# Attention kernel: negative maxima as two more rows of the queries' tile, zeroing and one weight split moved to VectorE

### What does this kernel compute?

```python
# LN is a layer norm without weights; ctx is 256 x 192; mask is all ones here
def xattn0(x, ctx, mask):                      # 16 heads of 16 channels
    q, k, v = heads(x @ Wq), heads(ctx @ Wk), heads(ctx @ Wv)
    s = einsum('bhid,bhjd->bhij', q, k) * 16 ** -0.5
    s = where(mask, s, -max_float)
    return merge(softmax(s, -1) @ v) @ Wo

def soft_moe(x):                               # 8 experts of 128 slots, hidden 1024
    xn, sn = rmsnorm(x) * gamma, rmsnorm(slots) * gamma_s
    logits = einsum('bnd,esd->bnes', xn, sn)
    dispatch, combine = softmax over n, softmax over (e, s)
    eo = gelu(slots_in @ w1 + b1) @ w2 + b2    # slots_in = dispatch-weighted xn
    return combine @ eo

def xattn1(x, ctx):                            # 16 heads of 64 channels
    return merge(softmax(q @ k.T * 64 ** -0.5, -1) @ v) @ w_out + b_out

def token_shift_ffn(x):
    return sigmoid(xr @ W_r.T) * (relu(xk @ W_k.T) ** 2 @ W_v.T)

x = x + xattn0(LN(x), ctx, mask)
x = x + soft_moe(LN(x))
x = x + xattn1(LN(x), ctx)
x = x + token_shift_ffn(LN(x))           # xr, xk: mixes with the token before
```

### Which lines change?

The negative maxima of a pair of heads are transposed into two rows that the queries' tile had free (rows 0 and 1 for the high parts, 32 and 33 for the low), and the keys' tile holds ones in the rows of its head. So the product of keys and queries adds the maxima itself, and the two selector products of each head, their tiles and the zeroing of one are gone; the maxima of a group take four transposes instead of two. The 16-channel blocks are laid around the four rows by the `rows` table. For the odd heads the ones come by two transfers from a row that GpSimd fills; for the even heads the mask product brings them. VectorE zeroes the keys' tile at its start, where GpSimd did it. The low part of the second half of the second attention's query weights (`wq1`) is taken by VectorE after its layer norm, where GpSimd took it beside the end of the experts; GpSimd's zeroing of `v1_lo` and its split of `wo` wait accordingly. The cut parts of the diff are the declarations of semaphores and counts of `w1_lo` lowered by one.

```diff
--- before.py
+++ after.py
@@ -115,6 +115,7 @@
     GH = H // GR
     OG = 2
     RH = 2 * HD0
+    LO_ROWS = 32
     HR = P // 2
     M = E * S
     PAIRS = E // 2
@@ -203,8 +204,6 @@
         slot_bn = x1[:, 1, 64:64 + 6 * E].rearrange("p (e i) -> p e i", i=6)
         slot_mv = x1[:, 1, 128:128 + 2 * E].rearrange("p (e i) -> p e i", i=2)
         sum_inv = xn[0:HR, 0, :]
-        maxT = prob_hi[:, :, 0, :]
-        head_row = prob_lo[:, 0, :, :].rearrange("p a (b n) -> p (a b) n", b=2)
         mask_row = prob_lo[:, 1, 0, :]
         mask_rows = prob_lo[:, 1, 1, 0:P]
         place.close()
...
@@ -523,6 +521,7 @@
             pe.wait_ge(g_lo, lo_of(whole))
             if kind == "k":
                 pe.wait_ge(mask_made, 1)
+                pe.wait_ge(mask_zero, 2)
             if j % 2 == 0:
                 pe.wait_ge(rows_made, 4)
             else:
@@ -548,14 +547,16 @@
 
             dst = pe_task_begin(pe, f"m{g}")
             pe.wait_ge(max_ready, GH * g + GH)
-            for t in range(NT):
-                last = nc.tensor.transpose(dst[0:GH, t * P:t * P + P], head_max[:, t, GH * g:GH * g + GH], ident[:, :])
+            for pair in range(GH // 2):
+                h0 = GH * g + 2 * pair
+                for t in range(NT):
+                    last = nc.tensor.transpose(halves(dst)[0:2, pair, t * P:t * P + P], head_max[:, t, h0:h0 + 2], ident[:, :])
             last.then_inc(g_ready, 1)
 
         def pe_scores0(pe, n):
 
             if n % GH == 0:
-                pe.wait_ge(kpad_zero, 2)
+                pe.wait_ge(kpad_ones, 32)
                 pe.wait_ge(g_hi, hi_of(f"q{n // GH}"))
                 pe.wait_ge(g_lo, lo_of(f"k{n // GH}"))
             at_least(pe, max_ready, n - 1)
@@ -567,16 +568,14 @@
         def pe_shifted0(pe, n):
 
             if n % GH == 0:
-                pe.wait_ge(head_row_made, 1)
                 pe.wait_ge(g_lo, lo_of(f"m{n // GH}"))
             if n < 2:
                 pe.wait_ge(g_lo, lo_of(("k3", "k2")[n]))
                 pe.wait_ge(g_hi, hi_of(("k3", "k2")[n]))
             at_least(pe, exp_ready, n - 1)
             for t in range(NT):
-                last = products(halves(bank(T0 + n % 2))[:, t, :], [
-                    (head_row[:, n % GH, :], maxT[:, n // GH % 2, :]),
-                    (k_pad[:, n, t * P:t * P + P], q_rows[:, n // 2, :])])
+                last = nc.tensor.matmul(halves(bank(T0 + n % 2))[:, t, :], k_pad[:, n, t * P:t * P + P],
+                                        q_rows[:, n // 2, :], start=True, stop=True)
             last.then_inc(st_ready, 1)
 
         def pe_heads0(pe, n):
@@ -826,8 +825,7 @@
                 pe.wait_ge(q1_lo, 2 * (1, 3)[j - 2])
             if j == 0:
                 pe.wait_ge(x2_made, 1)
-                pe.wait_ge(wq_lo, 1)
-                pe.wait_ge(w1_lo, 1)
+                pe.wait_ge(wq_lo, 2)
                 pe.wait_ge(g_lo, lo_of("zT"))
             for i in range(2):
                 cols = slice((2 * j + i) * P, (2 * j + i + 1) * P)
...
@@ -961,10 +959,7 @@
                 return
             elif name[0] == "m":
                 g = int(name[1])
-                act.wait_ge(maxT_zero, 1)
-                if g >= 2:
-                    act.wait_ge(st_ready, GH * (g - 1))
-                nc.scalar.activation(maxT[0:GH, g % 2, :], src[0:GH, 0:N], ACT.Copy).then_inc(g_hi, 1)
+                nc.scalar.activation(q_rows[0:2, 2 * g:2 * g + 2, :], halves(src)[0:2, :, :], ACT.Copy).then_inc(g_hi, 1)
                 return
             elif name[0] == "k" and name[1] != "p":
                 j = int(name[1])
@@ -1031,8 +1026,8 @@
 
             full, hi, _ = split_of(name)
             if name[:2] == "wf":
-                act.wait_ge(w1_lo, 2)
-                act.wait_ge(wq_lo, 1)
+                act.wait_ge(w1_lo, 1)
+                act.wait_ge(wq_lo, 2)
                 act.wait_ge(ring_loaded[slot_of(RAW_F)][0], 16 * uses(RAW_F))
             else:
                 act.wait_ge(ring_loaded[slot_of(RAW_QO)]["qo".index(name[1])], 16 * uses(RAW_QO))
@@ -1204,8 +1199,8 @@
                 last = dve_lo(qk_c[:, kind, 1, i, :], halves(src)[:, 0, :], qk_c[:, kind, 0, i, :])
             elif name[0] == "m":
                 g = int(name[1])
-                last = nc.vector.tensor_tensor(maxT[32:32 + GH, g % 2, :], src[0:GH, 0:N], maxT[0:GH, g % 2, :].bitcast(F32),
-                                               ALU.subtract)
+                pairs = slice(2 * g, 2 * g + 2)
+                last = dve_lo(q_rows[LO_ROWS:LO_ROWS + 2, pairs, :], halves(src)[0:2, :, :], q_rows[0:2, pairs, :])
             elif name[0] == "k" and name[1] != "p":
                 j = int(name[1])
                 last = nc.vector.tensor_copy(k_pad[HR:P, 4 * j + 1:4 * j + 4:2, :], halves(src)[HR:P, :, :])
@@ -1273,6 +1268,9 @@
                                     ALU.mult).then_inc(o0_ready, 1)
 
         def dve_attention0(dve):
+            for i in range(2):
+                r = slice(HR - HR * i, P - HR * i)
+                nc.vector.memset(k_pad[r, i:H:2, :].bitcast(F32), 0.0).then_inc(kpad_zero, 1)
             dve.wait_ge(x_loaded, 16)
             dve_layernorm(dve, x_norm, x_in, xn, HD0 ** -0.5).then_inc(xn_made, 1)
             dve.wait_ge(mask_loaded, 16)
@@ -1358,9 +1356,9 @@
                 if j == 1:
                     dve_unit_lo(dve, U_SLOT + 3)
 
-        def dve_wq0_lo(dve):
-            full, hi, lo = split_of("wq0")
-            dve.wait_ge(w1_hi, SPLITS.index("wq0") + 1)
+        def dve_wq_lo(dve, name):
+            full, hi, lo = split_of(name)
+            dve.wait_ge(w1_hi, SPLITS.index(name) + 1)
             dve_lo(lo, full, hi).then_inc(wq_lo, 1)
 
         def dve_experts(dve):
@@ -1393,7 +1391,7 @@
                 if e + 1 < E:
                     w2_lo_of(e + 1, 0)
                 else:
-                    dve_wq0_lo(dve)
+                    dve_wq_lo(dve, "wq0")
                 dve.wait_ge(eo_part, e + 1)
                 dve.wait_ge(b2_loaded[e % 2], 16 * (e // 2 + 1))
                 at_least(dve, eo_lo_made, e - 1)
@@ -1414,6 +1412,7 @@
             last.then_inc(x2_made, 1)
             dve.wait_ge(x2_made, 1)
             dve_layernorm(dve, x2_norm, x2, xn, HD1 ** -0.5).then_inc(xn_made, 1)
+            dve_wq_lo(dve, "wq1")
             for name in ("zT", "vp0", "vp1", "vp2"):
                 dve_task_lo(dve, name)
             dve_q1_lo(dve, 0)
...
@@ -1520,11 +1519,9 @@
             nc.gpsimd.memset(ones[:, :], 1.0).then_inc(ones_made, 1)
             nc.gpsimd.memset(rows[:, :, :, :].rearrange("p i a n -> p (i a n)").bitcast(F32), 0.0).then_inc(rows_zero, 1)
             nc.gpsimd.memset(mask_row.bitcast(F32), 0.0).then_inc(mask_zero, 1)
-            for i in range(2):
-                r = slice(HR - HR * i, P - HR * i)
-                at_least(pool, mask_zero if i == 0 else kpad_zero, 1)
-                nc.gpsimd.memset(k_pad[r, i:H:2, :].bitcast(F32), 0.0).then_inc(kpad_zero, 1)
-            pool.wait_ge(kpad_zero, 2)
+            pool.wait_ge(mask_zero, 1)
+            nc.gpsimd.memset(mask_row[32:33, :].bitcast(F32), 1.0).then_inc(mask_zero, 1)
+            pool.wait_ge(mask_zero, 2)
             pool.wait_ge(xn_made, 1)
             pool.wait_ge(rows_loaded, 16)
             for i in range(2, 4):
@@ -1532,13 +1529,10 @@
                 at_least(pool, rows2_made, i - 2)
                 nc.gpsimd.tensor_copy(rows[r, i, :, :].rearrange("p a n -> p (a n)"), rows_raw[r, 0:4 * P]).then_inc(rows2_made, 1)
             pool.wait_ge(rows2_made, 2)
-            nc.gpsimd.memset(maxT.bitcast(F32), 0.0).then_inc(maxT_zero, 1)
             nc.gpsimd.memset(v_pad[:, :, :, :].rearrange("p t h w -> p (t h w)"), 0.0).then_inc(consts_made, 1)
             pool.wait_ge(consts_made, 3)
             for t in range(NT):
                 nc.gpsimd.memset(v_pad[:, t, :, HR:HR + HD0], 1.0).then_inc(vpad_zero, 1)
-            nc.gpsimd.tensor_tensor(head_row, ident[:, 0:GH].unsqueeze(2).to_broadcast([P, GH, P]),
-                                    ident[:, 32:32 + GH].unsqueeze(2).to_broadcast([P, GH, P]), ALU.add).then_inc(head_row_made, 1)
             pool.wait_ge(slotsT_loaded, 16)
             pool.wait_ge(small_loaded, 80)
             for c in range(DT):
@@ -1574,10 +1568,9 @@
 
             pool.wait_ge(w2_lo, 2 * E)
             pool_k_both(pool, 1)
-            pool_split1(pool, "wq1")
-            pool.wait_ge(eo_part, E)
+            pool.wait_ge(eo_last, 1)
             nc.gpsimd.memset(v1_lo[:, :, :, 1, :].bitcast(F32), 0.0).then_inc(v1_lo_zero, 1)
-            pool.wait_ge(xn_made, 2)
+            pool.wait_ge(wq_lo, 2)
             pool_split1(pool, "wo")
             pool.wait_ge(x2_made, 1)
             nc.gpsimd.tensor_tensor(x2_bias[:, :, :], x2[:, :, :], b_out[:, :].unsqueeze(1).to_broadcast([P, NT, D]),
@@ -1609,6 +1602,11 @@
             sp.dma_start(x_in[:, :, :], a["x"].rearrange("(t p) d -> p t d", p=P)).then_inc(x_loaded, 16)
```

(22 more changed lines are left out.)

### Where does the old version spend its time?

How to read it: one execution, slowest core, us unless ns; L and a number is a source line. 1 busy time by engine, 2 the same in 40 slices (tenths; PEclk the granted TensorE clock), 3 DMA queues, 4 the chain that set the end, 5 groups by cost and what they waited for, 6 DMA issues and landing times.

```text
span 210.5 us, 3931 instructions; the slowest of 8 cores (207.5 to 210.5 us)
## 1 busy us (share of the span) xinstructions
PE 190.5 (91%) x1382; PEld 174.9 (83%) x1382; DVE 151.9 (72%) x319; ACT 128.8 (61%) x310; POOL 82.4 (39%) x78
## 2 busy tenths in 40 slices
PE   7998899998977699999999999959978799999983
PEld 7988799997866599999999999834667798998973
DVE  0627948888757976899986786966497859764783
ACT  2344744832249679972876776762468989855081
POOL 8492090390023500084333307662816467750000
PEclk9999999999999999999999999976999999999999
DMA  5563899915580006989999999999900000000001
GB/s 112 162 218 77 218 237 406 378 76 50 171 230 0 0 3 195 246 263 187 258 207 318 297 290 269 266 220 235 232 23 2 5 0 0 3 0 0 3 0 50
DMA packets 11492, 31.08 MB, mean 148 GB/s; under 512 B 2386, under 2 KB 8082, under 8 KB 8722
## 3 DMA queue, kind: packets, MB, share of 16 engines
q1 hardware_dynamic: 8018, 26.84, 44.4%
q0 software_dynamic: 2560, 3.15, 11.8%
q10 hardware_dynamic: 896, 0.85, 1.5%
HBM read 26.38 MB, written 0.26 MB: 127 GB/s over the span
## 4 chain that ended last, share of the span: by engine, by line
PE 65%; DVE 16%; issue 7%; ACT 6%; DMA 4%; POOL 1%; DVEq 0%; ACTq 0%; POOLq 0%
PE bank L481 26%; PE bank L780 7%; PE bank L594 7%; PE bank L502 6%; PE bank L669 4%; DMA b_sb<-in_b 4%; PE bank L878 3%; ACT ex L389 3%; DVE prob_lo L413 2%; PE bank L378 2%; PE bank L798 2%; PE bank L617 2%; PE bank L563 2%; PE bank L712 2%; DVE eo_s L413 1%
## 5 line engine op out<-in xcount | busy, mean ns | idle before, releaser
L425 POOL TENSOR_TENSOR ex<-ex,row_inv 128x512 f32<-128x512 f32 x20 | 21.3, 1067 | 23.1 <-DVE row_inv L410 23.0
L481 PE MATMUL bank<-slots_sb,ring 128*128 128x128 f32 x256 | 30.0, 275 | 0.0
L481 PEld LDWEIGHTS bank<-slots_sb,ring 128*128 128x128 f32 x256 | 29.3, 192 | 0.0
L780 PE MATMUL bank<-w_s,h_s 128*128 128x256 f32 x192 | 24.9, 286 | 0.6 <-issue 0.6
L416 POOL TENSOR_TENSOR eo_s<-eo_raw,eo_s 128x256 fp32r<-128x256 f32 x7 | 8.3, 1185 | 41.1 <-ACT eo_s L1114 41.1
L780 PEld LDWEIGHTS bank<-w_s,h_s 128*128 128x128 f32 x192 | 23.5, 191 | 1.0 <-issue 1.0
L1103 ACT ACTIVATE ex<-bank,b_sb 128x128 f32<-128x128 f32 x64 | 18.0, 384 | 5.4 <-PE bank L481 5.4
L413 DVE TENSOR_TENSOR w_s<-ring,w_s 128x1024 fp32r<-128x1024 f32 x16 | 19.5, 1219 | 0.5 <-ACT w_s L1054 0.5
L1054 ACT ACTIVATE w_s<-ring 128x1024 fp32r<-128x1024 f32 x16 | 16.9, 1065 | 2.5 <-PE bank L780 2.2
L389 ACT ACTIVATE ex<-bank,neg_max 128x256 f32<-128x256 f32 x32 | 14.9, 474 | 4.0 <-DVE neg_max L404 3.7
L378 PE MATMUL bank<-ident,ex 128*128 128x128 f32 x80 | 12.3, 276 | 4.2 <-DVE prob_lo L413 2.4
(11 more groups left out here) (230 smaller groups left out, 508.9 us busy)
## 6 DMA issues: line engine op xcount, KB each, us to landing
ring<-in_w SPq DMA_DIRECT2D x16, 1024.0 KB, 10.9
k_both<-k POOLq DMA_DIRECT2D x8, 256.0 KB, 10.1
k_low<-k SPq DMA_DIRECT2D x8, 256.0 KB, 10.4
kv_raw<-in_w_kv SPq DMA_DIRECT2D x2, 768.0 KB, 14.3
sT_raw<-in_slotsT SPq DMA_DIRECT2D x1, 1024.0 KB, 6.9
slot_raw<-in_slots SPq DMA_DIRECT2D x1, 1024.0 KB, 16.9
b_sb<-in_b POOLq DMA_DIRECT2D x8, 128.0 KB, 8.8
ring<-in_w_q SPq DMA_DIRECT2D x1, 1024.0 KB, 15.8
```

The costliest lines, as they stand in the source:

```text
L425: nc.gpsimd.tensor_tensor(ex[:, u % 4, :, :], ex[:, u % 4, :, :], row_inv[:, u % 4, :].unsqueeze(2).to_broadcast([P, 2, N]), ALU.mult).the ...
L481: last = nc.tensor.matmul(dst, l, r, start=i == 0, stop=i == len(prods) - 1)
L780: last = nc.tensor.matmul(bank(O0 + e % 2)[:, 0:D], l, r, start=hc == 0 and i == 0, stop=hc == HT - 1 and i == 2)
```

### How long did it take before?

| | |
|---|---|
| time, median of 3 | 212.16 us (212.15 to 212.48) |
| profiled execution, its own time | 212.31 us |
| its span, slowest core | 210.5 us |
| spans of cores 0 to 7, us | 207.5, 208.6, 210.5, 209.1, 209.1, 208.3, 209.7, 210.5 |
| granted clock of cores 0 to 7 | 0.998, 0.998, 0.984, 0.990, 0.990, 0.998, 0.992, 0.984 |
| busy share of the span (core 7) | TensorE 91%, VectorE 72%, ScalarE 61%, GpSimd 39% |
| chain that ended last, by engine | TensorE 65%, VectorE 16%, issue 7%, ScalarE 6%, DMA 4%, GpSimd 1% |
| input x landed, VectorE starts | 6.34 us |
| GpSimd zeroes the keys' tile | 3.66 us, from 3.68 us |
| first scores on TensorE | 16.33 us |

### What did the forecast say?

It took TensorE to bound the first attention, and VectorE's low part, slow beside GpSimd's split, to hold TensorE at the experts' end. 212.2 - 2.4 - 2.4 - 1.5 = 205.9 us, range 204.0 to 208.0 us.

### Did it help?

About level: a run takes 0.47% less time than it did.

| | before | after |
|---|---|---|
| time, median of 20 runs | 212.28 us | 211.5 us (209.73 to 214.18) |
| ratio of after to before | | 0.9953, 95% interval 0.9933 to 0.9973 |
| span of the profiled execution, slowest core | 210.5 us | 208.6 us |
| span of its fastest core | 207.5 us | 204.5 us |

What follows compares the result with a forecast made beforehand.

Steps and rivals of the forecast that it cites:

- second and third gains: End of the experts: 2.4 us from VectorE's low part without GpSimd's split beside it; 1.5 us from the clock holding.
- first attention's term: First attention: 32 selector products dropped (3.8 us), eight transposes added (0.9 us), wait for wider maxima (0.5 us); net 2.4 us.
- second term: End of the experts: moving GpSimd's weight split to VectorE, hidden behind the layer norm, shortens VectorE's last low part; 2.4 us.
- clock term: End of the experts: with TensorE's wait gone the clock holds on all cores; up to 1.9 us, counted as 1.5 us.
- the zeroing on VectorE is free: Kernel start: zeroing moves to VectorE, which idles until the input lands at 6.3 us; no time counted.
- the ones land in time: Before the first attention: the rows of ones land before the first scores at 16.3 us; no time counted.
- The forecast's rival: Ones' transfers queue behind zeroing and input loads, first scores start 8 us late, 213.5 us; slower was given 0.03.

### Why was the prediction wrong?

The forecast was 205.9 us, 6.3 us less than before, as a sum of three gains: 2.4 us in the first attention, 2.4 us at the end of the experts, 1.5 us from a clock that would hold. The measured change was about 1 us, so 5.3 us are missing.

**The main cause: the second attention waits for a copy of the keys' low part (SyncE's transfer `k_low<-k` within the chip's memory), and that copy did not move with the rest.** The forecast's second and third gains did arise ahead of it: the experts' last low part took 0.43 us instead of 2.83, the clock no longer fell there, and on core 7 the transposes of the second layer norm started 5.1 us earlier (142.94 instead of 148.08 us). Then TensorE stood still for 2.56 us until the copy had landed, and the second attention's first product started at 150.72 instead of 153.28 us. Five of the eight cores waited so, for 1.3 to 2.7 us. The three that did not wait ended at 204.5 to 205.2 us, the other five at 207.2 to 208.6. The metric is the slowest core, so what three cores gained counted for nothing. The proof: with nothing but the copy issued 5 us earlier the changed kernel took 209.04 us (0.986 of before, where the change alone is at 0.9953), 2.0 us less by these ratios, though on three cores the first product was still 0.4 to 2.7 us late. With also a 768 KB load moved behind the copies it took 208.69 us, and no core of the profiled execution waited. That is 2.0 to 2.6 us of the missing 5.3; about as much, 2.1 us, is missing in the first attention.

**The step that failed** is that the forecast took an earlier layer norm for an earlier second attention. It followed the end of the experts up to the layer norm and the weight split behind it, but did not ask what else the first product of the second attention needs. Before, the copy landed in time on all cores but one (0.64 us of wait there), so the page of core 7 showed no wait for it. The last piece of its first half had landed there at 149.98 us, 3.3 us ahead of the product. After, it landed at 150.47 us, where the product was due at about 148.2 us, 5.2 us behind the transposes as on the cores that did not wait. Two readings of the profile before gave the hint: the copy was issued at 134 us behind a wait for VectorE's low part of the expert weights, which it does not need, and the 16 DMA engines were busy without a gap from 134 to 151 us (4.00 MB at 235 GB/s on core 7). It is the same after, again on core 7 (busy tenths and GB/s in slices, then the queues):

```profile
DMA  9999999999999999999999999999999999999999
...
DMA packets 3779, 3.70 MB, mean 218 GB/s; under 512 B 222, under 2 KB 3770, under 8 KB 3777
```

Two copies of the keys share that time, one issued by SyncE and one by GpSimd; the packets of SyncE's queue took 63.2% of the 16 engines' time and those of GpSimd's 84.7%. The Trainium skill, page "DMA: Bandwidth & Descriptors", section "Issuing engines are not separate DMA queues", says that transfers of all issuing engines run on the same 16 engines and interleave; the trace agrees, as the two shares add up to more than the whole, and pieces of 256 KB take a median of 9.9 us to land from SyncE and 10.5 us from GpSimd in the same stretch.

**The first attention's term was mis-sized: 0.3 us instead of 2.4.** The forecast took all the time that TensorE saves there as gain. TensorE's work shrank as counted (0.23 us instead of 0.48 per head, 0.45 instead of 0.22 us of transposes per group). But TensorE was the bound by little: with less to do it comes to wait for VectorE. TensorE's busy time of core 7 between 26 and 50 us fell from 23.92 to 22.99 of 24 us, and at the end VectorE's program has eleven small steps (the norm of the experts' slots) ahead of the last reciprocal. Moving these steps behind it brought the output product 0.8 us earlier in the changed kernel and nothing in the kernel before, where VectorE then idled 2.19 us for TensorE. So of the 2.4 us about 1.1 reached TensorE's last head product (32.5 us after the first scores instead of 33.6), and only 0.3 us of these got past VectorE's queue (the output product starts 35.6 instead of 35.9 us after the first scores). The rest went into waits ahead of that, by the traces; no run isolates them. On core 7 the chain runs from 32.8 to 37.0 us over ScalarE's copy of the maxima (0.60 us), VectorE's low part (0.68), a reciprocal (1.77), its product (0.42) and the next maximum (0.61).

**The second term was right in size and reason.** That term was 2.4 us at the end of the experts. That GpSimd's weight split was what stretched VectorE's low part was read off the two durations, and the kernel before with the weight split alone moved showed it: 0.42 or 0.43 us on all cores instead of 2.83. The Trainium skill, page "SBUF — State Buffer", section "SBUF: two separate sides", says that VectorE with two inputs in this memory and a GpSimd instruction that reads it exclude each other for a whole instruction, and that the one that starts first goes first. The trace agrees with the first half: before, VectorE's 2.83 us ended 0.28 us after GpSimd's 2.39 us had, so a short instruction lasted as long as a long one beside it. It does not show the second: by the records VectorE's instruction started first, at 136.97 us against 137.13, and yet it was the one held.

**The clock term held in its place and came back in others.** The forecast counted 1.5 us for a clock that would not fall at the end of the experts, and at 134 to 150 us no core of the changed kernel lost it. Elsewhere it fell: to half speed behind the wait for the copy on cores 1 and 7 (mean 0.83 between 150 and 160 us), and in the first attention on core 4, where it costs most: its output product started 37.2 us after the first scores, against 35.6 on the others, 1.6 us. Between 60 and 74 us it fell on cores 1, 3 and 4 (mean 0.88, before 1.00 on all cores), at no cost: from the output product to the transposes of the second layer norm these cores took the same 90.9 to 91.0 us as four of the five others. In the first attention the clock fell on 5 of 40 cores over the profiled executions of the five kernels that have the new one, and on none of the 24 cores of the three that have the old one. TensorE's idle time just ahead of these falls grew with the shorter program: between 22 and 28 us it was busy for 4.83 us on core 4 after, and for 5.10 us before. That this brings the falls fits the count but is not shown; no run isolated it. The forecast saw a clock as something to win back and did not ask where the shorter stages would lose it.

**What was sound:** that the zeroing on VectorE is free (two times 1.76 us, done at 5.2 us on core 7, where the layer norm starts earlier than it did before), and that the ones land in time; the first scores start at 15.6 to 16.7 us, where they started at 15.8 to 16.9. The forecast's rival, that the ones come 8 us late, did not happen; its 213.5 us do not add up either, as 205.9 and 8 us make 213.9.

**How far the sum closes.** With the copy early, the load late and the eleven steps moved, the changed kernel takes 207.81 us, 4.1 us less than the 211.86 us of before beside it. The 2.2 us that are still missing to the forecast's 6.3 would be, by size, the 1.3 us of the first attention that did not reach TensorE's last head product, and clock falls on single cores; this last division is argued from the traces, not measured by itself. A second transfer also came late at times: on core 0 of the changed kernel the last expert's bias took 9.7 us to land, and TensorE stood another 1.1 us for what depends on it.

### What carries over to other kernels?

Before an earlier finish is counted to the end, list every input of the next stage and how much slack each has, transfers above all: an input that shows no wait today is the next bound when its slack is less than the gain. Count a gain on the slowest core, since a wait that varies from core to core takes it back even where some cores see all of it. And when an engine that is busy 99% of a stretch gets less work, compare it with the second engine's program in order: small steps queued ahead of an urgent one cost nothing until then.

### What did the runs show of the hardware that was not expected?

- An earlier issue of a transfer does not bring it in by as much. With the keys' copy issued 4.2 to 6.4 us earlier, its first half landed 2.1 us earlier on the mean of the cores, between 6.8 us earlier and 2.1 us later. On core 1, issued 5.7 us earlier, its pieces took a median of 15.0 instead of 10.8 us to land, and the wait stayed at 2.7 us. This is one execution of each kernel.
- The same idle time does not do the same to the clock on all cores: before, all eight cores waited 2.5 us for the same instruction; on three the granted clock stayed at full speed, on five it fell to half (0.50 at 140 to 142 us).
